# Row tiles of an attention filled to 64 and 62 rows, and its weighted values in two halves

### What is the reference?

```python
def _gqa(x, qw, qb, kw, kb, vw, vb, ow, ob):
    q = (x @ qw + qb).reshape(B, S, 16, 8).transpose(0, 2, 1, 3)
    k = (x @ kw + kb).reshape(B, S, 4, 8).transpose(0, 2, 1, 3)
    v = (x @ vw + vb).reshape(B, S, 4, 8).transpose(0, 2, 1, 3)
    k = jnp.repeat(k, 4, axis=1)
    v = jnp.repeat(v, 4, axis=1)
    scores = jnp.einsum('bhqd,bhkd->bhqk', q, k) / np.sqrt(8)
    attn = jax.nn.softmax(scores, axis=-1)
    out = jnp.einsum('bhqk,bhkd->bhqd', attn, v)
    return out.transpose(0, 2, 1, 3).reshape(B, S, D) @ ow + ob
...
src = _rmsnorm(x + _gqa(...), norm1_w)
src = src + _moe(src, ...)          # 8 experts, top 2, with a capacity
return _rmsnorm(src, norm2_w)
```

### What was edited?

The score matmuls take 64 rows of each tile in place of 50, the maxima matmuls 62 in place of 48. The rows of the shift move from 48 and 49 to 62 and 63. The rows between are ones in the keys, as before, and zeros in the queries, set by two new fills on VectorE in the setup of each ffn block. The weighted values of a step are computed in two halves of 256 queries, one before the second pair of scores and one after it.

```diff
-PRODUCTS, TILE = 48, 64
+TILE = 64
+SHIFT = TILE - 2
...
-                rows = slice(TILE * r, TILE * r + PRODUCTS)
+                rows = slice(TILE * r, TILE * r + SHIFT)
                 pe.matmul(PS[:, MAX_AT + (2 * n + r) % MAX_BANKS, :], q_op[rows, 2 * u + p, qt * P:(qt + 1) * P],
...
-                    row = TILE * r + PRODUCTS + i
+                    row = TILE * r + SHIFT + i
                     sp.dma_start(q_op[row:row + 1, 2 * u:2 * u + 2, :].rearrange("o p (j n) -> o (p j) n", n=P),
...
-                    rows = slice(TILE * r, TILE * r + PRODUCTS + 2)
+                    rows = slice(TILE * r, TILE * (r + 1))
                     pe.matmul(PS[:, (i + r) % SCORE_BANKS, :], k_op[rows, u, kt * P:(kt + 1) * P],
...
-            def values(g):
+            def values(g, part):
                 u, st = divmod(g, STEPS)
                 kt = st % NT
-                pe.wait_ge(F["p"], REP * (g + 1))
-                if kt == 0 and g:
-                    pe.wait_ge(F["ot"], g // NT)
+                cols = slice(part * HALF // 2, (part + 1) * HALF // 2)
+                if part == 0:
+                    pe.wait_ge(F["p"], REP * (g + 1))
+                    if kt == 0 and g:
+                        pe.wait_ge(F["ot"], g // NT)
                 for h in range(REP):
-                    ins = pe.matmul(PS[32 * h:32 * h + 32, 6, :], v_aug[:, kt, u, :], probs[:, g % 2, h, :],
-                                    start=(kt == 0), stop=(kt == NT - 1))
-                ins.then_inc(F["pv"], 1)
+                    ins = pe.matmul(PS[32 * h:32 * h + 32, 6, cols], v_aug[:, kt, u, :], probs[:, g % 2, h, cols],
+                                    start=(kt == 0 and part == 0), stop=(kt == NT - 1 and part == 1))
+                if part:
+                    ins.then_inc(F["pv"], 1)
...
                 maxima(2 * g)
                 if g < len(beside) and beside[g]:
                     piece_tensor(pe, beside[g], tail, more)
+                if g:
+                    values(g - 1, 0)
                 scores(g, 1)
                 maxima(2 * g + 1)
                 if g:
-                    values(g - 1)
-            values(NS - 1)
+                    values(g - 1, 1)
+            for part in range(2):
+                values(NS - 1, part)
...
+                    if piece == ("normed", 1):
+                        for r in range(2):
+                            dve.memset(q_op[TILE * (r + 1) - 32:TILE * (r + 1), :, :], 0.0).then_inc(blank, 1)
```

More of the change, by code:

```diff
@@ L811, in program @@
                    (count[:, 0, :], 0.0)]
+        blank = signal("f_blank")
         weights_in = signal("f_weights_in")
@@ L1756, in experts_block @@
                 sp.wait_ge(filled, len(f_fills))
+                sp.wait_ge(blank, 2)
                 for u in range(F_KV):
```

### What does the profiler show before the change?

One profiled execution on the slowest core, in us unless ns is written; L12 is line 12 of the kernel. 1 busy time (PEld: TensorE's weight loads), 2 busy tenths in 40 slices (PEclk: granted clock), 3 DMA queues, 4 the chain that ended last, 5 costly groups with the idle time before them and its releaser, 6 DMA issues.

```text
span 4147.9 us, 59764 instructions
## 1 busy us (share of the span) xinstructions
PE 3309.6 (80%) x20306; PEld 1786.6 (43%) x20306; DVE 2933.1 (71%) x8465; ACT 1997.3 (48%) x3734; POOL 716.3 (17%) x542
## 2 busy tenths in 40 slices
PE   5666675587888888787999999999377888888887
PEld 4565664011124233145676767777011214124145
DVE  5988987787875867724786867776686884866813
ACT  3233322276664765742333333333176774765662
POOL 3222222000000100000554545454100000000000
PEclk8787777589888899988999999999589988999898
DMA  2011011000000000000000000000200000000000
GB/s 59 1 31 31 0 31 32 29 22 13 4 31 1 16 18 1 1 1 32 1 1 1 1 1 1 1 1 1 60 18 16 1 28 7 4 30 1 1 1 21
DMA packets 65585, 57.58 MB, mean 14 GB/s; under 512 B 15040, under 2 KB 49152, under 8 KB 65280
## 3 DMA queue, kind: packets, MB, share of 16 engines
q1 hardware_dynamic: 65280, 53.78, 4.8%
HBM read 41.03 MB, written 12.19 MB: 13 GB/s over the span
## 4 chain that ended last, share of the span: by engine, by line
PE 61%; DVE 23%; ACT 6%; issue 4%; SPq 2%; DMA 2%; PEld 1%; PEldq 0%; DVEq 0%; another core or an unknown queue 0%; ACTq 0%; POOL 0%; POOLq 0%
PE ps L1215 11%; DVE mpart L1152 8%; PE ps L1205 7%; PE ps L1330 6%; PE ps L1571 5%; PE ps L1319 5%; PE ps L1138 5%; PE ps L1599 5%; ACT probs L1304 4%; DVE work L651 4%; DVE best L648 3%; PE ps L1482 3%; PE ps L1585 2%; PE ps L560 2%; PE ps L1486 1%
## 5 line engine op out<-in xcount | busy, mean ns | idle before, releaser
L1152 DVE TENSOR_REDUCE mpart<-ps 128x1 f32<-128x512 f32 x2048 | 1287.4, 682 | 291.5 <-PE ps L1138 278.0
L1304 ACT ACTIVATE probs<-ps 128x512 f32<-128x512 f32 x2048 | 1108.9, 595 | 467.6 <-PE ps L1205 465.4
L1205 PE MATMUL ps<-q_op,k_op 50*128 50x512 bf16 x2048 | 440.7, 427 | 245.2 <-ACT probs L1304 186.1
L1215 PE MATMUL ps<-probs,v_aug 128*32 128x512 f32 x4096 | 620.9, 682 | 1.2 <-ACT probs L1304 1.2
L1138 PE MATMUL ps<-k_op,q_op 48*128 48x512 bf16 x2048 | 453.5, 439 | 197.2 <-DVE mpart L1152 140.3
L1205 PEld LDWEIGHTS ps<-q_op,k_op 50*128 50x128 bf16 x2048 | 100.1, 94 | 952.8 <-ACT probs L1304 726.2
L1627 ACT ACTIVATE c_p<-ps,c_shift 128x128 f32<-128x128 f32 (+7 forms) x256 | 190.3, 743 | 532.6 <-DVE c_shift L1671 532.5
L1374 DVE SCALAR_TENSOR_TENSOR src<-ps,wt,src 128x128 f32<-128x128 f32 x512 | 144.1, 344 | 416.8 <-PE ps L1330 416.8
L1717 POOL TENSOR_TENSOR c_p<-c_p,c_rec 128x128 f32<-128x128 f32 (+7 forms) x256 | 293.2, 1146 | 267.0 <-DVE c_rec L1678 266.3
L1571 PE MATMUL ps<-qk 128*128 128x512 f32 (+3 forms) x768 | 297.5, 497 | 17.6 <-issue 9.9
L1599 PEld LDWEIGHTS ps<-c_pT,c_v 128*128 128x128 f32 x2304 | 286.4, 192 | 56.9 <-issue 49.0
(11 more groups left out here) (229 smaller groups left out, 4590.0 us busy)
## 6 DMA issues: line engine op xcount, KB each, us to landing
q_op<-q_dram SPq DMA_DIRECT2D x384, 32.0 KB
v_win<-v_dram SPq DMA_DIRECT2D x32, 320.0 KB, 7.1
q_dram<-q_part SPq DMA_DIRECT2D x24, 256.0 KB, 2.1
k_op<-k_dram SPq DMA_DIRECT2D x64, 48.0 KB
v_dram<-v_tok SPq DMA_DIRECT2D x4, 512.0 KB, 3.5
f_w<-in_L_ffn_w SPq DMA_DIRECT2D x2, 1024.0 KB
k_op<-k_dram SPq DMA_DIRECT2D x64, 32.0 KB
q_op<-sh SPq DMA_DIRECT2D x128, 4.0 KB, 1.8
```

Of the source, the lines that this page charges most:

```text
L1152: dve.tensor_reduce(mpart[:, col:col + 1], PS[:, MAX_AT + (2 * n + r) % MAX_BANKS, :], AX, ALU.max).then_inc(F["mxd"], 1)
L1205: pe.matmul(PS[:, (i + r) % SCORE_BANKS, :], k_op[rows, u, kt * P:(kt + 1) * P], q_op[rows, 2 * u + p, qh * HALF:(qh + 1) * HALF], start=T ...
L1215: ins = pe.matmul(PS[32 * h:32 * h + 32, 6, :], v_aug[:, kt, u, :], probs[:, g % 2, h, :], start=(kt == 0), stop=(kt == NT - 1))
L1304: act.activation(probs[:, g % 2, h, :], PS[:, i % SCORE_BANKS, :], ACT.Exp, scale=scale).then_inc(F["p"], 1)
```

### How fast was the old version?

| | |
|---|---|
| time, median of 3 runs (range) | 4170.18 us (4158.24 to 4174.09) |
| time of the profiled execution | 4149.72 us |
| its span | 4147.9 us |
| TensorE matmuls busy | 3309.6 us (80%) |
| VectorE busy | 2933.1 us (71%) |
| ScalarE busy | 1997.3 us (48%) |
| mean granted TensorE clock (share of full) | 0.878 |

### What was predicted before the run?

The prediction took VectorE as nearest to bounding the attention stage. From 4170 us it took 77 us for the halves and 20 us for the clock, and added 10 us for the fills: 4083 us, range 3980 to 4170 us.

### What happened to the run time?

The kernel now needs 3.5% less time.

The changed kernel took 4021.18 us (median of 4 runs, 4009.36 to 4028.67), the kernel before beside it 4164.21 us: a ratio of 0.9654, 95% interval 0.9617 to 0.9690. The profiled execution took 4017.22 us (span 4015.4 us). The two ffn blocks, from their first weight load to the next block's (the second: to the store of the output), took 1174.2 and 1175.8 us, against 1256.1 and 1231.6 us before. That is 137.7 us less; the spans differ by 132.5 us, as the blocks that the change does not touch took 5 us more in all.

What follows compares the result with a forecast made beforehand.

Steps and rivals of the forecast that it cites:

- largest term: Attention steps: weighted values in two halves shorten the burst that starves ScalarE and VectorE; 0.15 us a step, 77 us back.
- smallest gain: Attention steps: 20 us back for TensorE's clock, from filled rows perhaps keeping it up and a shorter step packing TensorE more densely.
- a larger gain as a real chance: Attention steps: far more than 20 us from the clock, as 74 against 60 exponentials in 50 us is 0.63 us a step.
- The fills: Setup of each ffn block: two fills on VectorE, 44 us in all, mostly hidden behind projections; 10 us counted as cost.
- The doubled weight loads: Attention steps: second weight loads for the halved values, 0.16 us for eight, mostly overlapping; no separate cost in the sum.
- The opposite outcome: Attention: TensorE at the lower clock is the limit, order buys nothing, loads and fills add: 4245 us; slower by over 0.5%: 0.10.

### Why was the prediction right, and which of its terms were not?

The kernel became faster by 143 us, and 4021.18 us lies in the range given (3980 to 4170 us). The sum gave 4083 us, 62 us too much. Its largest term, for the weighted values in two halves, was too large, and its smallest gain, for TensorE's clock, much too small. That the total still came into the range is in part luck: the two errors have opposite signs.

Some words first. An attention step is counted from its first exponential to the next step's; 504 steps can be matched between two traces. Pieces are the small parts of neighbouring batches' other work that stand in the first 16 to 47 of the 64 steps of a batch. Half-clock time is the time in the attention stretches of the eight batches in which TensorE was granted 1.2 GHz and not 2.4 GHz.

**The main cause is TensorE's granted clock.** In the attention steps the kernel before spent 413 us at the half clock of 1.2 GHz, and the changed kernel 129 us. Of the 136.0 us that the attention steps lost, 97.0 us lie in steps that a stretch at half clock touched in one of the two kernels. A step without pieces took 2.71 us at full clock in the kernel before, and 4.22 us where it lay wholly at half clock. Filling the row tiles moves the clock by itself: with the rows filled and the weighted values left whole at the end, the kernel took 4060.31 us (0.9709 of before), its half-clock time was 113 us, and the steps that ran at full clock in both kernels took the same time within 0.8 us in all. The half-clock time falls as the rows grow: with the scores alone filled it was 247 us, and with the maxima matmuls cut from 48 to 34 rows it was 574 us and the kernel 1.1% slower, though each matmul streams the same 512 columns in all of them, and takes 386 to 387 ns at full clock (median) with 34, 48, 50, 62 or 64 rows.

The prediction counted 20 us for the clock, and said that no row showed whether more rows keep it up. This was the mis-sized term: 97 us in place of 20. It did name a larger gain as a real chance, beside a pair of stretches that ran 74 exponentials in 50 us at full clock and 60 at 0.83. That pair mixes two things: the slower stretch holds seven steps with pieces, the faster none, so its 0.63 us a step is not the clock's alone. The Trainium skill, "TensorE: Matmul & The Clock Gate", Part 1, says that the clock gate is set "based on how busy the PE has been recently". Read as busy time alone, that would have left the clock where it was, and the filled rows would have saved nothing, since no matmul got longer. The runs differ from that reading: at the same columns and the same order of work, 252 rows in place of 196 (two maxima and two score tiles together) took 300 us of half-clock time away, and the measurement decides.

**The burst of the values.** The prediction expected two halves to return 0.15 us a step, 77 us, because a burst of 1.07 us withholds scores and maxima from engines that are done sooner. The row that it read this from does not show it: there the waits of 0.51 and 1.08 us had ended, at 831.03 and 831.25 us, as the values' burst began at 831.15 us, and what stood ahead of the scores they waited for was a burst of 1.07 us of a piece, which the row leaves out:

```profile
829.61 1.07 PE L908 MATMUL ps<-zT,f_kvw 128*64 128x512 f32 x2 [0.76 <-ACT qf L951]
830.61 0.39 PE L1205 MATMUL ps<-q_op,k_op 50*128 50x512 bf16 x2
```

Elsewhere the trace bears the mechanism out. In the last quarter of a batch, where no pieces stand, ScalarE waited 0.45 us and VectorE 0.25 us for the scores and maxima behind a burst of the values, and of the 465.4 us that ScalarE waited for scores in the whole kernel, 344 us were for scores with the values just ahead of them. The size was too large: at full clock in both kernels a step gained 0.107 us, 38.9 us in 364 steps. The gain is not spread evenly: 30.2 us of it lie in the last quarter of the batches, where a step went from 2.73 to 2.44 us, while the first half of the batches lost 7.7 us. There the pieces stand in the gap that now also takes half a burst, and VectorE has more maxima to empty in a step; which of these keeps the gain away was not tried. Length and place both matter. With filled rows, two halves one behind the other at the end gave 2.73 us a step in that quarter, and the whole burst between the two pairs of scores 2.74 us.

**The shares overlap.** Halves without filled rows took 4061.59 us (0.9724 of before), filled rows without halves 4060.31 us (0.9709), both 4021.18 us (0.9654). In the attention the fill alone took 90.2 us away, the halves alone 100.5 us, and both together 136.0 us. Each part lowers the half-clock time, to 113 and to 251 us of 413, and the time at half clock can be taken away only once. On top of the filled rows the halves leave it about where it was (113 and 129 us) and bring the attention from 1606.6 to 1560.8 us, by the order alone: 45.8 us less, where the steps at full clock in both kernels gained 47.7 us and the others lost 2.0 us. On top of the halves the filled rows bring 35.4 us: the steps that half clock touched gained 43.3 us, and the 410 others lost 7.9 us, for which no run gives the reason. How the halves lower the half-clock time, by shorter steps or by shorter gaps between TensorE's bursts, stays open as well.

**The costs.** The fills were counted at 10 us, out of 44 us of work at the pace of a reduction; they take 3.47 us each, 13.9 us for all four, and cost nothing, as VectorE still waits 2.73 us for TensorE behind them, and the setup took 84.8 us in both kernels. The doubled weight loads were expected to overlap. They do where it could be measured: 0.9 us over 447 steps at full clock with both halves placed together at the end. The opposite outcome that was named, a TensorE limited by the lower clock and by the loads, did not come, because the clock rose; its 4245 us do not follow from its terms either, as 4170 us, half of 82 us and 44 us make 4255 us.

### What carries over to other kernels?

Look at the granted clock stretch by stretch before counting matmuls: in a stage that swings between two clocks, as the attention did here, matmuls with more filled rows can make the kernel faster at the same columns, and matmuls with fewer rows can make it slower. Before a wait is put down to a burst, look at which burst stands ahead of what was waited for. When two parts of a change both feed the same loss, here the half-clock time, measure them apart; their gains will not add up. Cut a long burst on an in-order engine and spread it over the gaps, and see first what already stands in each gap: the whole burst moved ahead of the second pair of scores, beside other work, made the kernel with filled rows slower, from 4060.31 to 4185.76 us.

### What did the runs show of the hardware that was not expected?

- Padding rows of zeros against ones raised the granted clock: in the second batch 0.85 with tiles of 50 and 48 rows, 0.98 with 64 and 62. With the maxima cut to 34 rows it was 0.82.
- Weight loads of 50 and of 64 rows take the same time, 94 and 93 ns in the mean (92 and 92 ns in the median at full clock). The Trainium skill, "TensorE: Matmul & The Clock Gate", Part 2, "Step-by-step: what each phase is for", has their time follow the columns, "row count K doesn't matter here"; the trace agrees.
- The windowed attention ahead of the change has the same code in all kernels, and took 700.5 us before, 709.2 us after, and 701.4 to 716.0 us in the experiments. Its half-clock time (297 us before, 287 us after) does not explain it. So some 10 us between two kernels of this length can come from a stage that neither touches; why, was not settled.
